# Twelve experts for the first image half during the second half's attention, narrow norm statistics, rotation read from PSUM

## The chip, the cores and the metric

One core of one Trainium2 chip runs the whole kernel. The metric is the device time in microseconds of one execution, the median of several runs.

## The reference

One layer of a vision transformer for 16 images of 96x96: 36 patches and a class token, so 37 tokens of 256 features each.

```python
h = tokens(x)                                        # patches @ W.T + b, class token, positions
a = layernorm(h)
q, k, v = rope(a @ w_q.T), rope(a @ w_k.T), a @ w_v.T      # 16 heads of 16
s = causal(q k / 4 + q rel / 4); p = softmax(s)      # rel: by distance, clipped at 32
h = h + (p v + p rel) @ w_o.T
a = layernorm(h)
c = combine(sigmoid(a @ gate_w.T))                   # 4 of 8 groups, 8 of 32 experts, weights * 2.5
for e in 32 experts: h += c[:, e] * (silu(a wg_e) * (a wu_e)) wd_e
h += shared expert (twice 128 wide, no weight)
```

## The kernel before

The tokens lie along the free axis, transposed: hT is 128 x 2 x 592, two chunks of features by 16 x 37 tokens. They are worked in two halves of 8 images, 296 tokens each (t or g is 0 or 1). All weights and activations are float32; the expert stage splits both into a high part rounded to float32r and a low rest, and multiplies high by high, high by low, and low by high.

Each engine has a queue written out by hand; semaphores with constants order them. The order of a queue is the order of the calls in the code, and a wait at its head holds all that stands behind it.

- **Embedding** (TensorE line 322): six chunks of patches for half 0, then for half 1, in pieces between other work.
- **Norm**: mean (L293) by a matmul with a matrix of 1/256, so that all 128 rows hold it; centre (L581, VectorE); squares (L905, ScalarE); variance (L300, TensorE); root (L909, ScalarE); reciprocal of 128x296 (L587, VectorE). In the first norm query and key are computed from the centred values (L308), and scaled by the reciprocal afterwards (L614). The value's input is normalised by GpSimd (L1121).
- **Rotation**: qk in SBUF, a shuffle of neighbours (L620), a sine product on VectorE (L625), a cosine product on GpSimd (L1113), a sum for queries and one for keys (L633, L635).
- **Attention**: scores of four row strips (L366) in three rounds, copied out of PSUM by ScalarE (L935) and VectorE (L650); turned so that batch and head lie on partitions (L380), four windows of ten queries; softmax of a window on VectorE and ScalarE (L664 to L683, L947, L955); GpSimd writes probabilities by key and by distance (L1139); flips back (L409) with copies by both (L968, L688); contexts (L425), projection (L436), residual (L703). The two halves alternate window by window in every queue.
- **Second norm and routing**: as the first, with a normalised xn (L707), xhi (L981) and xlo (L713); logits (L504), sigmoid (L1058), then the routing on VectorE for all eight tiles of 74 tokens (L801 to L843), one transpose back and a way through DRAM that spreads one expert's weights over 128 rows (cb).
- **Experts**: 34 units of weights (2 shared, 32 routed), each for both halves: 68 units. For a unit TensorE does 12 matmuls of gate and up (L484) and, two experts later, 6 of down (L495) that accumulate in PSUM for the half. ScalarE: silu (L1043), high part (L1049), weight split (L987). VectorE: product (L780), low part (L787), low weights (L720). GpSimd: weighing by cb (L1165), at the start low parts (L1174) and low weights (L1148). Rings of four slots hold weights (wst, whi, wlo) and units; SyncE loads weights two experts ahead (L260) and cb rows (L266).

The steady loop of TensorE is

```python
for t in range(2):
    gate_up(n, slot, t, t, 2 * n + t - 1)
    down(2 * (n - 2) + t, (slot - 2) % RING, (2 * slot + t) % RING, t)
```

ScalarE's functions come in tables; a tiny activation (L914) loads one early.

## Time and profile before

| | us |
|---|---|
| median of 3 runs (283.12 to 284.57) | 283.86 |
| the profiled execution | 284.6 |
| its span, first to last instruction | 282.6 |
| TensorE busy | 256.0 (91%) |
| VectorE, ScalarE, GpSimd busy | 156.0, 116.6, 91.4 |

The span is what the views of the trace show; the execution's own time is 2.0 us longer. A matmul in float32 leaves two records, one in float32r one. "PE" is TensorE's matmuls, "PEld" its weight loads, DVE VectorE, ACT ScalarE, POOL GpSimd, SP SyncE. A group's mean is the duration of one record; matmuls are pipelined, so that consecutive ones start closer together than a mean suggests.

### The profile page before, as it was taken

Reading aid. Unit: us, or ns where it says so; the run is one execution under the profiler, and the core shown is the slowest. Engines: PE = TensorE matmul, PEld = TensorE weight load, DVE = VectorE, ACT = ScalarE, POOL = GpSimd, SP = SyncE. Lnnn points to the kernel's source line nnn. Section 1 sums busy time; section 2 is a strip of 40 time slices with the busy share of each in tenths; the row PEclk is TensorE's granted clock in tenths of the full one; section 3 lists DMA queues with packets and bytes.
Section 4 is the critical chain, followed back from the end, with each engine's and each line's share of the span. In section 5 each row is a group of like instructions: output and inputs, shape, how many; then the busy total and the mean of one; then the engine's idle time right before and its main releaser. Section 6 shows DMA issues by size and latency. Waiting matters only on the chain.

```text
span 282.6 us, 6257 instructions
## 1 busy us (share of the span) xinstructions
PE 256.0 (91%) x2100; PEld 234.6 (83%) x2100; DVE 156.0 (55%) x334; ACT 116.6 (41%) x242; POOL 91.4 (32%) x106
## 2 busy tenths in 40 slices
PE   8996848679599699789999999999999999999994
PEld 6774536667477489779999999999999999999994
DVE  1159295845644748856645455464545455464534
ACT  2010252515455437135545454544545454544430
POOL 5105050232412514135333333323333333333331
PEclk9999886859879979799999999999999999999999
DMA  7940000000022000007846454553635445552002
GB/s 257 359 171 24 27 23 2 18 25 13 25 69 58 0 2 0 1 13 254 254 131 155 140 135 161 128 167 111 173 111 161 135 142 154 130 166 71 15 3 86
DMA packets 13606, 28.75 MB, mean 102 GB/s; under 512 B 1367, under 2 KB 3831, under 8 KB 13591
## 3 DMA queue, kind: packets, MB, share of 16 engines
q1 hardware_dynamic: 11990, 26.39, 31.6%
q10 hardware_dynamic: 1601, 2.16, 2.2%
q8 instruction: 10, 0.16, 0.2%
q14 instruction: 5, 0.04, 0.0%
HBM read 27.26 MB, written 0.68 MB: 99 GB/s over the span
## 4 chain that ended last, share of the span: by engine, by line
PE 79%; DVE 13%; ACT 4%; issue 2%; POOL 1%; DVEq 0%; POOLq 0%
PE ps L484 39%; PE ps L495 19%; PE ps L322 4%; PE ps L392 3%; PE ps L308 3%; PE ps L425 2%; PE ps L409 2%; DVE turned L650 2%; PE ps L380 2%; PE ps L300 1%; DVE rs L587 1%; PE ps L316 1%; PE ps L293 1%; DVE st_mx L670 1%; DVE sc L664 1%
## 5 line engine op out<-in xcount | busy, mean ns | idle before, releaser
L1165 POOL TENSOR_TENSOR ac<-gu,cb 128x296 f32<-128x296 f32 x68 | 58.1, 856 | 112.4 <-DVE gu L780 107.4
L484 PE MATMUL ps<-xhi,whi 128*128 128x296 f32 x272 | 82.7, 304 | 1.8 <-DVE gu L780 1.7
L484 PE MATMUL ps<-xlo,whi 128*128 128x296 f32 x272 | 82.3, 303 | 0.0
L484 PE MATMUL ps<-xhi,wlo 128*128 128x296 f32 x272 | 82.1, 302 | 0.0
L780 DVE TENSOR_TENSOR gu<-sg,ps 128x296 f32<-128x296 f32 x68 | 31.0, 459 | 48.8 <-ACT sg L1043 45.5
L484 PEld LDWEIGHTS ps<-xhi,whi 128*128 128x128 f32 x272 | 52.3, 192 | 3.2 <-issue 3.1
L484 PEld LDWEIGHTS ps<-xlo,whi 128*128 128x128 f32 x272 | 52.5, 193 | 0.1
L484 PEld LDWEIGHTS ps<-xhi,wlo 128*128 128x128 f32 x272 | 52.2, 192 | 0.0
L1043 ACT ACTIVATE sg<-ps 128x296 f32<-128x296 f32 x68 | 28.2, 417 | 56.7 <-PE ps L484 55.7
L720 DVE TENSOR_TENSOR wlo<-wst,whi 128x768 fp32r<-128x768 f32 x30 | 29.4, 981 | 25.2 <-ACT whi L987 25.2
L495 PE MATMUL ps<-ahi,whi 128*128 128x296 f32 x136 | 40.8, 300 | 1.2 <-POOL alo L1174 1.1
L495 PE MATMUL ps<-alo,whi 128*128 128x296 f32 x136 | 40.7, 299 | 0.0
L495 PE MATMUL ps<-ahi,wlo 128*128 128x296 f32 x136 | 40.4, 297 | 0.0
L987 ACT CAST whi<-wst 128x768 fp32r<-128x768 f32 x34 | 28.3, 836 | 25.1 <-PE ps L495 25.1
L1049 ACT CAST ahi<-ac 128x296 fp32r<-128x296 f32 x68 | 29.3, 432 | 7.0 <-POOL ac L1165 7.0
L787 DVE TENSOR_TENSOR alo<-ac,ahi 128x296 fp32r<-128x296 f32 x64 | 30.9, 483 | 0.3 <-ACT ahi L1049 0.2
L495 PEld LDWEIGHTS ps<-ahi,whi 128*128 128x128 f32 x136 | 25.5, 188 | 1.6 <-ACT ahi L1049 1.3
L495 PEld LDWEIGHTS ps<-alo,whi 128*128 128x128 f32 x136 | 25.7, 189 | 0.0
L495 PEld LDWEIGHTS ps<-ahi,wlo 128*128 128x128 f32 x136 | 25.6, 188 | 0.0
L1139 POOL TENSOR_TENSOR yb<-sc,st_inv 128x100 f32<-128x100 f32 (+3 forms) x16 | 8.5, 550 | 26.6 <-DVE st_inv L683 25.0
L409 PE MATMUL ps<-cs,yb 128*74 128x128 f32 x74 | 11.5, 295 | 3.6 <-DVE turned L688 2.8
L409 PEld LDWEIGHTS ps<-cs,yb 128*74 128x74 f32 x74 | 8.2, 124 | 6.8 <-DVE turned L688 4.2
(100 smaller groups left out, 278.5 us busy)
## 6 DMA issues: line engine op xcount, KB each, us to landing
wst<-wexp SPq DMA_DIRECT2D x34, 384.0 KB, 4.0
cb<-combine SPq DMA_DIRECT2D x31, 296.0 KB, 3.7
wat<-wattn SPq DMA_DIRECT2D x4, 256.0 KB, 8.4
em<-emb SPq DMA_DIRECT2D x3, 272.0 KB, 4.2
em<-emb ACTq DMA_DIRECT2D x3, 272.0 KB, 6.3
ve<-rel_v ACTq DMA_DIRECT2D x1, 592.0 KB
out<-oT SPq DMA_DIRECT2D x2, 296.0 KB, 2.4
ve<-vt SPq DMA_DIRECT2D x4, 111.0 KB
```

The lines of the kernel that those rows point to most:

```text
L322: mm = nc.tensor.matmul(ps[:, 4 + 2 * t + m, 0:TP], em[:, c, m * 128:(m + 1) * 128], em[:, c, D + t * TP:D + (t + 1) * TP], start=(c == 0) ...
L409: mm = nc.tensor.transpose(ps[0:PAIR, FLIP_BANKS[g][n % 2], (q % FQ) * 128:(q % FQ + 1) * 128], yb[:, q, 0:PAIR], ident)
L484: mm = nc.tensor.matmul(ps[:, 2 * pair + mat, 0:TH], w[:, slot, a:a + 128], x[:, m, half(t)], start=(k == 0), stop=(k == 3 * MC - 1))
L495: mm = nc.tensor.matmul(ps[:, 4 + 2 * t + m, 0:TH], w[:, slot, a:a + 128], x[:, r, :], start=(start and k == 0), stop=(stop and k == 2), s ...
L720: nc.vector.tensor_tensor(wlo[:, slot, :], wst[:, slot, :], whi[:, slot, :].bitcast(F32), ALU.subtract).then_inc(wlo_ready, 1)
L780: nc.vector.tensor_tensor(gu[:, r, :], sg[:, pair, :], ps[:, 2 * pair + 1, 0:TH], ALU.mult).then_inc(gu_ready, 1)
L787: nc.vector.tensor_tensor(alo[:, r, :], ac[:, r, :], ahi[:, r, :].bitcast(F32), ALU.subtract).then_inc(alo_ready, 1)
L987: nc.scalar.copy(whi[:, slot, :], wst[:, slot, :]).then_inc(whi_ready, 1)
L1043: nc.scalar.activation(sg[:, pair, :], ps[:, 2 * pair, 0:TH], ACT.Silu).then_inc(silu_ready, 1)
L1049: nc.scalar.copy(ahi[:, r, :], ac[:, r, :]).then_inc(ahi_ready, 1)
L1139: nc.gpsimd.tensor_tensor(to, sc[:, c % 2, a:WIN, 0:keys(c)], st_inv[:, c % 2, a:WIN].unsqueeze(2).broadcast_to([128, WIN - a, keys(c)]), ...
L1165: nc.gpsimd.tensor_tensor(ac[:, r, :], gu[:, r if place is None else place, :], cb[:, slot, half(t)], ALU.mult).then_inc(act_ready, 1)
```

## The change

- The first half's attention runs alone. The second half's projections, scores, windows and flips come after it, and between them stand the first half's second norm, its logits and its routing, and units 0 to 3.
- The first NA = 12 experts are done for the first half only, as units 0 to 11, with one pair of PSUM banks for gate and up. Then experts 12 to 33 for both halves (units 12 to 55), and at the end experts 2 to 11 and the two shared ones for the second half (units 56 to 67); their weights are loaded and split a second time. The shared units skip the weighing.
- Routing is done per half, on four tiles, twice.
- Variance lands as 4 strips of 32 rows by 74 tokens, so root and reciprocal are 128x74; four matmuls with a column of the identity spread the result over 128 rows.
- The tables of cosine and sine are multiplied by that result (VectorE), and the rotation reads query and key from PSUM; the sine product is GpSimd's.
- SyncE moves values in 6 transfers a half, the second half's output goes out in two transfers; the constants are loaded behind three chunks of patches; the dummy matmuls that kept the clock up in the middle are gone.

The core of the diff (the lines taken out of the queues are those of the kernel above):

```diff
 HR = NV * L
-WARM_UP, TAIL_FILL = 4, 4
+
+NQ = 4
+RS = 300
+
+WARM_UP = 4
 NE = NSH + E
 RING = 4
 WE = 3 * 2 * 128
+
+
+NA = 12
+LAST = tuple(range(NSH, NA)) + tuple(range(NSH))
+NU = 2 * NE
+NJ = NE + NA
+UC = 2 * NE - NA
+HT = TH // PAIR
 
 C_BIAS = 0
...
+            def variance(k, t):
                 pe.wait_ge(sq_ready, 2 * k + t + 1)
                 for m in range(MC):
-                    mm = nc.tensor.matmul(ps[:, bank, 0:TH], mean_w, xn[:, m, half(t)],
+                    for j in range(NQ):
+                        a = t * TH + j * PAIR
+                        mm = nc.tensor.matmul(ps[32 * j:32 * (j + 1), VAR_BANKS[2 * k + t], 0:PAIR], mean_w[:, 0:32],
+                                              xn[:, m, a:a + PAIR], start=(m == 0), stop=(m == MC - 1),
+                                              skip_group_check=True)
+                mm.then_inc(var_done, 1)
+
+            def spread_rs(k, t):
+                pe.wait_ge(rs_ready, 2 * k + t + 1)
+                for j in range(NQ):
+                    bank = RS_BANKS[2 * k + t] + j // 2
+                    a = RS + (j % 2) * PAIR
+                    mm = nc.tensor.matmul(ps[:, bank, a:a + PAIR], ident[:, 32 * j:32 * j + 1].broadcast_to([128, 128]),
+                                          rs[:, :], start=True, stop=True)
+                mm.then_inc(rsb_done, 1)
+
+            def query_key(t, mat, s):
...
```

SyncE:

```diff
+            move_values(0)
+            for j in range(RING, RING + 2):
+                weights(j, j % RING, j)
+            move_values(1)
+            for j in range(RING + 2, 2 * RING):
+                weights(j, j % RING, j)
+            combined(0)
+            for j in range(NSH + 1, NSH + RING):
+                combine(j % RING, j, half(0), None)
+            for j in range(NSH + RING, NA):
+                combine(j % RING, j, half(0), last_unit(j - RING))
+                weights(j + 2, (j + 2) % RING, j + 2)
+            combined(1)
+            for j in range(NA, NA + 2 + RING):
+                combine(j % RING, j, slice(0, T), last_unit(j - RING))
...
```

TensorE, the order:

```diff
+            query_key(0, 0, 0)
+            variance(0, 0)
+            query_key(0, 0, 1)
+            spread_rs(0, 0)
+            query_key(0, 1, 0)
+            query_key(0, 1, 1)
+            embed(1, em2_in, range(2, KP))
+            scores(0, 0, 0)
+            scores(0, 0, 1)
+            pe.wait_ge(h_ready, 3 * MC)
+            pe.wait_ge(table_ready, 2)
+            pe.wait_ge(rs_copied, 1)
+            mean(0, 1)
+            scores(0, 1, 0)
+            scores(0, 1, 1)
+            scores(0, 2, 0)
+            scores(0, 2, 1)
+            variance(0, 1)
+            turn(0, 0)
+            turn(0, 1)
+            pe.wait_ge(sd_ready, 2)
+            for i in range(NV):
+                values(0, i)
+            turn(0, 2)
+            turn(0, 3)
+            flip(0, 0, 2)
+            query_key(1, 0, 0)
+            query_key(1, 0, 1)
+            pe.wait_ge(v_copied, 2)
+            spread_rs(0, 1)
+            flip(0, 2, NF)
+            context(0, 0)
+            context(0, 1)
+            pe.wait_ge(table_ready, 4)
+            pe.wait_ge(rs_copied, 2)
+            query_key(1, 1, 0)
+            project(0)
+            query_key(1, 1, 1)
+            pe.wait_ge(h2_ready, MC)
+            mean(1, 0)
+            values(1, 0)
+            values(1, 1)
+            variance(1, 0)
+            values(1, 2)
+            spread_rs(1, 0)
+            scores(1, 0, 0)
+            scores(1, 0, 1)
+            logits(0)
+            scores(1, 1, 0)
+            scores(1, 1, 1)
+            scores(1, 2, 0)
+            scores(1, 2, 1)
+            pe.wait_ge(xhi_ready, 1)
+            pe.wait_ge(xlo_ready, 1)
+            pe.wait_ge(v_copied, 4)
+            gate_up(0, 0, 0, 2)
+            turn(1, 0)
+            turn(1, 1)
+            pe.wait_ge(sig_ready, 1)
+            gate_up(1, 1, 0, 4)
+            turn(1, 2)
+            turn(1, 3)
+            flip(1, 0, 2)
+            gate_up(2, 2, 0, 2, 1, 1)
+            flip(1, 2, 6)
+            pe.wait_ge(gu_ready, 2)
+            down(0, 0, 0, 0, start=True)
+            flip(1, 6, NF)
+            down(1, 1, 1, 0)
+            context(1, 0)
+            context(1, 1)
+            gate_up(3, 3, 0, 2, 3, 3)
+            pe.wait_ge(ctx_ready, 2 * MC)
+            def turn_combine(t):
+                pe.wait_ge(comb_ready, t + 1)
+                for i in range(HT):
+                    mm = nc.tensor.transpose(ps[0:E, 7, i * PAIR:(i + 1) * PAIR], g_cw[:, i, :], ident[0:PAIR, 0:PAIR])
+                mm.then_inc(combT_done, 1)
+            turn_combine(0)
+            project(1)
...
+            def early(u):
+                gate_up(u, u % RING, 0, 2, u, u)
+                down(u - 2, (u - 2) % RING, (u - 2) % RING, 0)
+            early(4)
+            pe.wait_ge(h2_ready, 2 * MC)
+            mean(1, 1)
+            early(5)
+            variance(1, 1)
+            early(6)
+            spread_rs(1, 1)
+            pe.wait_ge(xhi_ready, 2)
+            early(7)
+            logits(1)
+            early(8)
+            early(9)
+            turn_combine(1)
+            early(10)
+            early(11)
...
+            for i in range(NA):
+                u, j = UC + i, NE + i
+                gate_up(j, j % RING, 1, 2 * (u % 2), u - 1, u - 1)
+                for _ in range(2 if i < 2 else 1):
+                    down_any(done)
+                    done += 1
+            for u in range(done, NU):
+                down_any(u)
...
```

VectorE:

```diff
+            def tables(t):
+                dve.wait_ge(rsb_done, t + 1)
+                if t:
+                    dve.wait_ge(cos_ready, 2)
+                    dve.wait_ge(sin_ready, 2)
+                for c, to in ((C_COS, cosr), (C_SIN, sinr)):
+                    nc.vector.tensor_tensor(
+                        to[:, :].rearrange("p (a b n) -> p a b n", a=2, n=L),
+                        rs_all(0, t).rearrange("p a (b n) -> p a b n", n=L),
+                        col(c, L).unsqueeze(1).unsqueeze(1).broadcast_to([128, 2, HB // 2, L]),
+                        ALU.mult).then_inc(table_ready, 1)
+            def shuffle(t, mat):
+                dve.wait_ge(qk_done, 2 * t + mat + 1)
+                if t:
+                    dve.wait_ge((qrot_ready, krot_ready)[mat], t)
+                bank = QK_BANKS[t][mat]
+                nc.vector.stream_shuffle(qksw[:, mat, :, :], ps[:, bank:bank + 2, 0:TH], swap).then_inc(shuf_ready, 1)
+            def cosine(t, mat):
+                dve.wait_ge(table_ready, 2 * t + 1)
+                bank = QK_BANKS[t][mat]
+                nc.vector.tensor_tensor(qkc[:, mat, :, :], ps[:, bank:bank + 2, 0:TH],
+                                        cosr[:, :].unsqueeze(1).broadcast_to([128, MC, TH]),
+                                        ALU.mult).then_inc(cos_ready, 1)
...
+            embed(0)
+            centre(0, 0)
+            deviation(0, 0)
+            shuffle(0, 0)
+            tables(0)
+            cosine(0, 0)
+            shuffle(0, 1)
+            cosine(0, 1)
+            rotated_queries(0)
+            spread_even(0)
+            rotated_keys(0)
+            embed(1)
+            score_copy(0, 0, 0)
+            score_copy(0, 0, 1)
+            centre(0, 1)
+            for r in range(1, NR):
+                score_copy(0, r, 0)
+                score_copy(0, r, 1)
+            deviation(0, 1)
+            softmax_top(0, 0)
+            softmax_top(0, 1)
+            softmax_bottom(0, 0)
+            softmax_top(0, 2)
+            softmax_bottom(0, 1)
+            softmax_top(0, 3)
+            softmax_bottom(0, 2)
+            softmax_bottom(0, 3)
+            tables(1)
+            shuffle(1, 0)
+            flip_copy(0, 3)
+            cosine(1, 0)
+            flip_copy(0, 5)
+            flip_copy(0, 7)
+            flip_copy(0, 9)
+            context_add(0, 0)
+            rotated_queries(1)
+            context_add(0, 1)
+            spread_even(1)
+            residual(0)
+            shuffle(1, 1)
+            cosine(1, 1)
+            centre(1, 0)
+            rotated_keys(1)
+            deviation(1, 0)
+            normalise(0)
+            score_copy(1, 0, 0)
+            split_x(0)
+            score_copy(1, 0, 1)
+            for r in range(1, NR):
+                score_copy(1, r, 0)
+                score_copy(1, r, 1)
+            softmax_top(1, 0)
+            softmax_top(1, 1)
+            softmax_bottom(1, 0)
+            softmax_top(1, 2)
+            softmax_bottom(1, 1)
+            softmax_top(1, 3)
+            softmax_bottom(1, 2)
+            softmax_bottom(1, 3)
+            gate_times_up_early(0)
+            gate_times_up_early(1)
+            flip_copy(1, 3)
+            route_groups(0)
+            flip_copy(1, 5)
+            route_masked()
+            flip_copy(1, 7)
+            route_top()
+            flip_copy(1, 9)
+            route_weights(0)
+            context_add(1, 0)
+            context_add(1, 1)
+            gate_times_up_early(2)
+            residual(1)
+            gate_times_up_early(3)
+            centre(1, 1)
+            gate_times_up_early(4)
+            deviation(1, 1)
+            gate_times_up_early(5)
+            normalise(1)
+            split_x(1)
+            gate_times_up_early(6)
+            split_low(8, 0, last_unit(4) + 1)
+            gate_times_up_early(7)
+            route_groups(1)
+            split_low(9, 1, last_unit(5) + 1)
+            route_masked()
+            gate_times_up_early(8)
+            split_low(10, 2, last_unit(6) + 1)
+            route_top()
+            gate_times_up_early(9)
+            route_weights(1)
+            split_low(11, 3, last_unit(7) + 1)
+            gate_times_up_early(10)
+            split_low(12, 0, last_unit(8) + 1)
+            gate_times_up_early(11)
...
```

ScalarE:

```diff
+            def copy_rs(t):
+                act.wait_ge(table_ready, 2 * t + 2)
+                if t:
+                    act.wait_ge(xn_ready, t)
+                nc.scalar.copy(rsw[:, :].rearrange("p (a c) -> p a c", a=2), rs_all(0, t)).then_inc(rs_copied, 1)
...
+            load_table(ACT.Sqrt)
+            squares(0, 0)
+            root(0, 0)
+            copy_rs(0)
+            spread_odd(0)
+            score_copy(0, 0, 0)
+            score_copy(0, 0, 1)
+            score_copy(0, 1, 0)
+            squares(0, 1)
+            score_copy(0, 1, 1)
+            score_copy(0, 2, 0)
+            score_copy(0, 2, 1)
+            root(0, 1)
+            distance_scores(0, 0)
+            load_table(ACT.Exp)
+            distance_scores(0, 1)
+            exponent(0, 0)
+            exponent(0, 1)
+            distance_scores(0, 2)
+            value_copy(0)
+            exponent(0, 2)
+            distance_scores(0, 3)
+            flip_copy(0, 0)
+            flip_copy(0, 1)
+            exponent(0, 3)
+            copy_rs(1)
+            split_high(0, 0)
+            flip_copy(0, 2)
+            flip_copy(0, 4)
+            flip_copy(0, 6)
+            flip_copy(0, 8)
+            split_high(1, 1)
+            context_half(0, 0)
+            context_half(0, 1)
+            load_table(ACT.Sqrt)
+            spread_odd(1)
+            squares(1, 0)
+            root(1, 0)
+            value_copy(1)
+            split_high(2, 2)
+            split_x(0)
+            score_copy(1, 0, 0)
+            score_copy(1, 0, 1)
+            gate_scores(0)
+            for r in range(1, NR):
+                score_copy(1, r, 0)
+                score_copy(1, r, 1)
+            load_table(ACT.Exp)
+            distance_scores(1, 0)
+            distance_scores(1, 1)
+            exponent(1, 0)
+            exponent(1, 1)
+            distance_scores(1, 2)
+            split_high(3, 3)
+            exponent(1, 2)
+            distance_scores(1, 3)
+            flip_copy(1, 0)
+            exponent(1, 3)
+            flip_copy(1, 1)
+            silu(0, 2, 0)
+            silu(1, 4, 1)
+            act_high(0, 0, True)
+            act_high(1, 1, True)
+            flip_copy(1, 2)
+            flip_copy(1, 4)
+            silu(2, 2, 0, 1)
+            split_high(4, 0, 1)
+            flip_copy(1, 6)
+            flip_copy(1, 8)
+            context_half(1, 0)
+            context_half(1, 1)
+            split_high(5, 1, 2)
+            silu(3, 2, 1, 2)
+            combine_copy(0)
+            act.wait_ge(row_done, 1)
+            nc.scalar.copy(cb[:, NSH, 0:TH], ps[:, 6, 0:TH]).then_inc(row_ready, 1)
+            act_high(2, 2)
+            def early(u):
+                silu(u, 2, u % 2, u - 1)
+                split_high(u + 2, (u + 2) % RING, last_unit(u + 2 - RING) + 1)
+                act_high(u - 1, (u - 1) % RING)
+            early(4)
+            squares(1, 1)
+            early(5)
+            root(1, 1)
+            early(6)
+            split_x(1)
+            early(7)
+            gate_scores(1)
+            early(8)
+            early(9)
+            combine_copy(1)
+            early(10)
+            silu(11, 2, 1, 10)
+            act_high(10, 10 % RING)
+            act_high(11, 11 % RING)
...
```

GpSimd:

```diff
+            sine(0, 0)
+            sine(0, 1)
+            normalise(0)
+            pool.wait_ge(y_zero, 1)
+            for c in range(NWIN):
+                probabilities(0, c)
+            sine(1, 0)
+            normalise(1)
+            split_low(0, 0)
+            split_low(1, 1)
+            sine(1, 1)
+            split_low(2, 2)
+            for c in range(NWIN):
+                probabilities(1, c)
+                if c == 0:
+                    split_low(3, 3)
+            for u in range(NSH):
+                act_low(u, gu)
+            split_low(4, 0, 1)
+            for u in range(NSH, NA):
+                if u == NSH:
+                    pool.wait_ge(row_ready, 1)
+                else:
+                    combined(u, u % RING)
+                weigh(u, u % RING, u % RING, 0)
+                act_low(u, ac)
+                if u + 3 < 2 * RING:
+                    split_low(u + 3, (u + 3) % RING, u)
```

## Rows read from the trace of the kernel before

**Rows 1.** The page of the kernel before: granted clock in 40 slices, DVE's split of weights.
```profile
PEclk9999886859879979799999999999999999999999
...
L720 DVE TENSOR_TENSOR wlo<-wst,whi 128x768 fp32r<-128x768 f32 x30 | 29.4, 981 | 25.2 <-ACT whi L987 25.2
```

**Rows 2.** Windows: span, then busy us (x instructions) of PE, PEld, DVE, ACT, POOL, PEclk, DMA.
```profile
0.00:127.40 127.40, 104.49 (x985) 83.36 (x985) 74.60 (x176) 45.15 (x87) 36.81 (x42) 0.87 0.18 60
127.40:278.10 150.70, 150.70 (x1112) 150.70 (x1113) 79.75 (x154) 71.46 (x155) 54.59 (x64) 1.00 0.48 136
```

**Rows 3.** The chain that ended last, steady stage and end (start us, us, what).
```profile
139.00 1.62 PE ps L484 x12
140.62 0.82 PE ps L495 x6
...
274.82 3.29 PE ps L495 x24
278.14 1.28 DVE oT L890 x3
```

**Rows 4.** The chain again, milestones of the front, and a variance step.
```profile
33.69 1.07 PE ps L366 x48
...
75.67 4.17 PE ps L425 x128
...
99.73 3.07 PE ps L484 x12
102.80 1.01 PE ps L300 x4
```

**Rows 5.** Windows of a low-clock stretch, columns as in rows 2.
```profile
75.00:82.00 7.00, 6.35 (x140) 5.67 (x140) 1.85 (x6) 2.40 (x5) 3.27 (x3) 0.51 0.24 79
```

**Rows 6.** Groups by shape, 0 to 135 us, of statistics and rotation (busy us, mean ns, idle before).
```profile
L587 DVE RECIPROCAL rs<-sd 128x296 f32<-128x296 f32 x4 | 8.0, 2000 | 7.2 <-ACT sd L909 7.2
...
L780 DVE TENSOR_TENSOR gu<-sg,ps 128x296 f32<-128x296 f32 x10 | 4.4, 457 | 5.0 <-PE ps L484 3.3 <-ACT sg L1043 1.7
...
L620 DVE STREAM_SHUFFLE qksw<-qk 128x1184 f32<-128x1184 f32 x2 | 3.0, 1482 | 0.0
...
L1121 POOL TENSOR_TENSOR xn<-dT,rs 128x592 f32<-128x592 f32 x2 | 2.9, 1437 | 12.5 <-DVE rs L587 12.5
...
L683 DVE RECIPROCAL st_inv<-st_sum 128x10 f32<-128x10 f32 x8 | 1.7, 217 | 0.3
```

**Rows 7.** Groups by shape, 0 to 135 us, of splits, weighing, copies and table loads.
```profile
L1165 POOL TENSOR_TENSOR ac<-gu,cb 128x296 f32<-128x296 f32 x10 | 8.8, 893 | 20.6 <-DVE gu L780 15.6 <-ACT cb L1074 3.2 <-ACT ahi L1049 1.4
...
L1148 POOL TENSOR_TENSOR wlo<-wst,whi 128x768 fp32r<-128x768 f32 x4 | 7.8, 1956 | 14.3 <-ACT whi L987 14.3
...
L968 ACT COPY turned<-ps 74x512 f32<-74x512 f32 x10 | 5.8, 576 | 3.4 <-PE ps L409 3.2
L987 ACT CAST whi<-wst 128x768 fp32r<-128x768 f32 x7 | 5.7, 830 | 0.9 <-PE ps L495 0.9
...
L914 ACT ACT_TABLE_LOAD x4 | 5.1, 1283 | 5.0 <-issue 5.0
```

**Rows 8.** Timeline of DVE: two low parts of x, first and last step of the routing.
```profile
98.08 1.55 DVE L713 TENSOR_TENSOR xlo<-xn,xhi 128x592 fp32r<-128x592 f32 x1
...
108.51 0.78 DVE L713 TENSOR_TENSOR xlo<-xn,xhi 128x592 fp32r<-128x592 f32 x1 [0.57 <-ACT xhi L981]
109.20 0.41 DVE L801 TENSOR_TENSOR g_sc<-g_s,cs 74x256 f32<-74x256 f32 x1
...
121.94 0.42 DVE L843 TENSOR_TENSOR g_cw<-g_w,g_inv 74x256 f32<-74x256 f32 x1
```

**Rows 9.** Timeline of all engines: a table load, the activation behind it, a wait of PE.
```profile
106.40 1.28 ACT L914 ACT_TABLE_LOAD   x1
...
107.70 0.20 ACT L914 ACTIVATE warm<-cs 128x1 f32<-128x1 f32 x1
...
115.52 0.38 PE L484 MATMUL ps<-xhi,whi 128*128 128x296 f32 x1 [1.74 <-DVE gu L780]
```

954 lines of the change are left out of this document (402 added, 552 removed).

## The prediction

> **What bounds the kernel now.** I read the windows first. TensorE (PE) is busy 150.70 of 150.70 us from 127.4 us on, at full clock, and 104.49 of 127.40 us before that, at a mean clock of 0.87 [rows 2]; the slices show where the clock falls [rows 1]. So there are two stages. In the second, the chain shows one pattern over and over: 12 matmuls of gate and up in 1.62 us, 6 of down in 0.82 us, 2.44 us for one unit (one expert, one image half), and no wait of any kind [rows 3]. Nothing off PE matters there. 68 units are 165.9 us; 150.7 us hold 61.8 of them, so 6.2 units (15.2 us) are done before 127.4 us. In the first stage PE idles 22.9 us. A mean clock of 0.87, with PE at either 1.2 or 2.4 GHz, is 33 us at 1.2; at about 0.85 busy that is 14 us of work done at half speed. PE's own work there, at full clock, is 104.5 - 15.2 - 14 = 75 us. The end is therefore set by 241 us of PE work, 37 us of gaps and low clock ahead of 127.4 us, and 4.5 us behind the last matmul.
>
> The chain's milestones say where the front goes [rows 4]: scores of the first half begin at 33.69, its context at 75.67, the first expert matmul at 99.73 us. The two halves' attention alternate, so each covers the other's latencies, and almost no expert work exists to cover either.
>
> **The change, part by part.** It takes no matmul of the experts away. Its worth is the number of units that PE has done when it becomes saturated, against the time at which that happens.
>
> *Narrow statistics.* A reciprocal of 128x296 takes 2000 ns, one of 128x10 takes 217 ns [rows 6]. 74 columns, on the line between them, give 0.62 us (bounds 0.22 and 2.0). The root shrinks with it. Against that, PE gets a second step: 8 variance matmuls of 32 output rows, about 0.5 us instead of 1.0, and 4 that spread the result, 0.65 us. Both by the rows with records of the same kind: the contexts' 128 in 4.17 us, the wide variance's 4 in 1.01 us [rows 4]; 16 and 8 records lie between 0.5 and 4, and 0.3 and 2. Per norm 1.0 us less of latency, four times; one of the four is at the front, the others go into the walk below.
>
> *Rotation from PSUM.* The first half's query and key no longer wait for the reciprocal and a scaled copy. Walked with the durations of [rows 6]: variance at 15.7, root 16.5, reciprocal 17.2, spread 18.0; DVE's shuffle, two tables (0.46 each, as L780), cosine, shuffle, cosine end at 21.7; POOL's two sines (1.44 each, as L1121) at 22.4; sum, spread and key sum at 23.8; PE finishes the second half's embedding at 24.1. First scores at 24.1 us instead of 33.7: 9.6 us earlier, of which 3.9 us are the second half's projections, moved behind, and 2.0 the reciprocal.
>
> *First half alone.* Score rounds (ACT and DVE copies of 0.6 us between) to 29.8, four windows of softmax, DVE and ACT in turn, to 41.2, flips to 47.9, contexts to 51.4, projection to 54.8, second norm to 62.3, xhi and xlo at 64.7 us. No other half covers it: PE waits 7.0 us here. The largest gap, 3.0 us at 41 to 44, is the flip behind ACT's queue: last exponent, copy of the statistics (which waits for DVE's tables of the second half), a weight split of 0.83 us, and only then the copy that frees the bank.
>
> *Second half between the first experts.* Scores from 61.4, then gate_up 0, turns, gate_up 1, turns, two flips, up to 75.3. Here gate_up 2 waits for the first silu, which on ACT stands behind the last exponent (78.3), a copy and a table load of 1.28 us [rows 7]: PE idles 5.4 us. Then flips, into whose DVE copies the first half's routing is put, contexts to 94.6. Small waits in scores, flips and gate_up 3 add 6.8 us. Routing: eight tiles took DVE from 109.20 to 122.36 us, of which 2.2 are gate products and a wait [rows 8]; 11 us. Four tiles don't halve the fixed part: 6.2 us (5.5 to 8), now twice.
>
> *Units 4 to 11.* POOL does the weighing (0.89), the low part (about as long) and at first a weight split (1.96 [rows 7]) for each unit: 3.7 us against PE's 2.44. The half-0 row is copied at 100.7, so down 2 waits 1.3 us. The second half's norm then runs through the queues: root stands on ACT behind the high part of unit 4, which waits for POOL (109.6), and reloads a table; DVE's reciprocal stands ahead of the gate product that PE needs: 3.1 us at 110 to 113, then 2.6 for normalise and xhi. Routing of the second half waits for its sigmoid (122.8), with a weight split queued behind it on DVE: 3.3 us, and 3.1 us before the turn of the weights. With 1.3 more of small waits this stage idles 14.7 us. ACT's table loads go from 6 to 10.
>
> *DMA.* 12 experts' weights are loaded twice: 12 more of 384 KB, and the last 12 units need one every 2.44 us. Splits of the last 12: freed bank to new weights is a split on ACT (0.83 [rows 7]) and one on DVE (0.98 [rows 1]), 2.1 us with the hand-overs, against 2.44 us of PE work; the cover holds by 0.3 us. If it didn't, each of 12 units would pay. I count nothing. SP's value moves and combine rows are queued as before and land before use.
>
> **The sum.** Work in front: 75 less three fill matmuls and one broadcast, 73; 12 gate_ups of 1.62 and 10 downs of 0.82, 27.7; gaps 3.7 (start) + 7.0 + 5.4 + 6.8 + 14.7 = 37.6. Early units end at 138.3 us. Left are 165.9 - 27.7 = 138.2 us of pure PE work: last matmul at 276.5. Behind it only half an output, in two transfers: 3.4 instead of 4.5 us (rows 3 leave 4.5). Span 279.9. The profiled execution stood 2.0 us above its span, 284.6, and 0.7 above the median of 283.86: 281.2 us. Low clock comes on top. PE fell to 0.51 at 75 to 82 us [rows 5], after a wait. Five gaps of the walk are as long; each could cost 1.5 us, 7.5 in all; nothing if a copy or split ends later anyway. I take 0.3, near the lower end, as behind most of them PE waits for another engine again: **281.5 us**. A measurement of this kernel can tell some 0.5% (1.4 us) from no change.
>
> **Two rules weighed.** ACT's activation of 0.20 us starts at 107.70, right where the load of 1.28 us that began at 106.40 ends [rows 9]; so a load costs 1.28. The Trainium skill, "ScalarE: Activation LUTs", What ACT_TABLE_LOAD costs, adds a drain of 1380 ns to each: three loads on PE's path would give 285.6. The row leaves that no chance. Second, xlo took 1.55 us at 98.08 while POOL worked and 0.78 us at 108.51 when it did not [rows 8]; the stretch of units 4 to 11 has POOL busy 1.7 us of each 2.44.
>
> **Rivals.** (a) *The clock.* All five gaps are followed by 3 us at 1.2 GHz whose work is on the path: +7.5, **289 us**. It decides if the clock of 110 to 137 us has a mean under 0.8. For it: rows 5, and the gap of 1.74 us before 115.52 [rows 9], after which units ran slowly. Against: the absorbed part. Chance 0.25; the slower side. (b) *The queues drain.* DVE's routing and ACT's loads fit into waits that PE has anyway, and half of the 14.7 us is not there: **274 us**, 0.22. For it: gaps of my walk rest on orders in which one late item delays the next, so one early item removes two. Against: POOL's 3.7 us per unit. (c) *POOL and DVE in turn.* If each DVE instruction with both inputs in SBUF waits out a POOL instruction (half of 0.89, eight times in units 8 to 11), +3.4: **284.9 us**, 0.08. That is the shared-pair lock of "SBUF — State Buffer", two separate sides, in the Trainium skill; rows 8 agree for one pair. (d) *It doesn't do what it says*: half 1 arrives so late that the early units only replace the alternation that is lost, 284 us, 0.03.
>
> **How the numbers follow.** The walk (0.42) has a range of its own of 277 to 286: about 0.24 faster, 0.13 same, 0.05 slower. (a) is slower, (b) faster, (c) 0.05 same and 0.03 slower, (d) same. Faster 0.46, same 0.21, slower 0.33. The range 273 to 290 takes in (a) and (b) with their centres and leaves out less than 0.2.
>
> **What would show it.** Right: first scores near 24, xhi of the first half near 63, a PE gap of over 4 us just ahead of the third gate_up with ACT named, unit 11 ending near 138, then 2.44 us a unit to the end. Wrong: saturation before 132 (b); a granted clock under 0.8 from 110 to 137 us (a); DVE routing instructions at twice their time (c); splits naming PE's waits among the last 12 units, which I priced at nothing.

## The result, and the profile after

The change makes the kernel slower: 303.22 us in the median of 5 runs (297.09 to 305.66) beside 284.32 for the kernel before (5 runs, 283.12 to 285.23), a ratio of 1.054 with a 95% interval of 1.046 to 1.061. The prediction was 281.5 us with a range of 273 to 290. The profiled execution of the kernel after took 297.09 us, its span is 295.3. (Medians are of all runs and ratios of the undisturbed ones, and as the slowest runs of the kernel after, at the lowest granted clock, count as disturbed, its ratio of 1.054 is less than 303.22 over 284.32, 1.066.)

The page of the kernel after, its busy times and three of its slices:

```profile
span 295.3 us, 6460 instructions
PE 261.2 (88%) x2172; PEld 239.8 (81%) x2172; DVE 155.5 (53%) x353; ACT 132.2 (45%) x263; POOL 104.0 (35%) x114
PE   8997995799918698678689999999999999999995
DVE  0368537366473932144726645454545454577773
PEclk9999688999966899978599999999999999999999
```

The windows of the kernel after, columns as in [rows 2], cut at first scores, end of half 0's contexts, gate_up 0, end of half 1's contexts, end of unit 11's down (the prediction walked all of these but gate_up 0).

```profile
0.00:25.66 25.66, 22.63 (x100) 16.58 (x101) 11.13 (x19) 3.75 (x6) 9.67 (x11) 1.00 0.63 221
25.66:58.85 33.19, 27.28 (x382) 22.09 (x382) 18.16 (x41) 14.64 (x30) 10.71 (x12) 0.85 0.14 38
58.85:74.74 15.89, 15.35 (x200) 12.07 (x201) 9.94 (x17) 9.92 (x17) 3.26 (x2) 1.00 0.19 51
74.74:105.84 31.10, 20.82 (x257) 18.55 (x254) 18.89 (x67) 13.31 (x26) 9.38 (x12) 0.78 0.06 20
105.84:153.54 47.70, 36.44 (x220) 32.29 (x221) 18.40 (x61) 21.99 (x38) 21.29 (x20) 0.86 0.38 106
153.54:291.80 138.26, 137.99 (x1018) 137.77 (x1017) 78.11 (x147) 68.61 (x147) 49.73 (x57) 1.00 0.52 145
```

The last row answers to the steady stage of [rows 2, 3]: 138.26 us where the prediction had 138.2, PE without a wait, so the twelve units that follow the loop cost nothing extra. Everything was lost ahead of it. The early units end at 153.54 us instead of 138.3. By stages, measured less walked: 25.66 us, not 24.1 (+1.6); 33.19, not 27.3 (+5.9); from there to the end of half 1's contexts 46.99, not 43.2 (+3.8); 47.70, not 43.7 (+4.0). The clock was 0.85 in the second, 0.78 in the later part of the third (74.74 to 105.84), and 0.86 in the fourth.

The timeline of the kernel after shows what such a stage is made of (start us, us, engine, line, operation, tiles; in brackets the idle time before it and who ended it). First TensorE at 35 us and at the third gate_up:

```profile
35.07 4.87 PE L454 MATMUL ps<-wat,xn 128*111 128x256 f32 x12
39.77 1.45 PE L442 MATMUL ps<-cs,turned 74*128 74x74 f32 x20
89.77 0.59 PE L526 MATMUL ps<-xhi,whi 128*128 128x296 f32 x1 [7.43 <-ACT sg L1195]
```

The values matmuls took 4.87 us without waiting for anything, 2.79 in a run at full clock (below); the turn behind them, and with it the third softmax window, came some 2 us later. Then ScalarE and VectorE around unit 6:

```profile
121.17 1.28 ACT L1106 ACT_TABLE_LOAD   x1
122.47 0.32 ACT L1106 ACTIVATE sd<-ps,cs 128x74 f32<-128x74 f32 x1
122.81 1.28 ACT L1195 ACT_TABLE_LOAD   x1
124.10 0.42 ACT L1195 ACTIVATE sg<-ps 128x296 f32<-128x296 f32 x1
```

```profile
122.82 0.62 DVE L733 RECIPROCAL rs<-sd 128x74 f32<-128x74 f32 x1 [5.24 <-ACT sd L1106]
123.36 0.40 DVE L880 TENSOR_TENSOR gu<-sg,ps 128x296 f32<-128x296 f32 x1
```

The product for unit 5 (L880) had its inputs since unit 5's matmuls ended at 118.72; it stood behind the reciprocal, and TensorE waited 2.77 us for it at 123.81. The reciprocal itself takes the 0.62 us that was interpolated.

### The profile page after: what moved, and what is told of

It is laid out like the page before. It is cut to its first block, busy times and chain, and to the rows that moved or that the text cites. A ratio compares the mean times of both kernels' runs of the same rounds, so it can differ in the third digit from the quotient of the medians.

```text
span 295.3 us, 6460 instructions
## 1 busy us (share of the span) xinstructions
PE 261.2 (88%) x2172; PEld 239.8 (81%) x2172; DVE 155.5 (53%) x353; ACT 132.2 (45%) x263; POOL 104.0 (35%) x114
## 4 chain that ended last, share of the span: by engine, by line
PE 50%; DVE 3%; issue 1%; ACT 0%; POOL 0%; ACTq 0%; POOLq 0%
PE ps L526 33%; PE ps L537 17%; DVE wlo L872 1%; PE ps L509 1%; POOL alo L1401 0%; DVE gu L880 0%; ACT ahi L1204 0%; DVE oT L1085 0%; DVE g_rep L939 0%; PE ps L632 0%; DVE g_grep L925 0%; ACT sg L1195 0%; DVE g_top L936 0%; DVE g_gm L927 0%; DVE g_mk L929 0%
## 5 line engine op out<-in xcount | busy, mean ns | idle before, releaser
L526 PE MATMUL ps<-xhi,whi 128*128 128x296 f32 x272 | 84.1, 309 | 15.2 <-ACT sg L1195 7.4
L1393 POOL TENSOR_TENSOR ac<-gu,cb 128x296 f32<-128x296 f32 x64 | 56.7, 886 | 98.5 <-DVE gu L880 85.3
L1189 ACT CAST whi<-wst 128x768 fp32r<-128x768 f32 x46 | 38.4, 834 | 41.3 <-PE ps L537 41.3
L872 DVE TENSOR_TENSOR wlo<-wst,whi 128x768 fp32r<-128x768 f32 x38 | 37.5, 987 | 28.6 <-ACT whi L1189 28.5
L880 DVE TENSOR_TENSOR gu<-sg,ps 128x296 f32<-128x296 f32 x68 | 30.9, 458 | 38.3 <-PE ps L526 30.6
L1195 ACT ACTIVATE sg<-ps 128x296 f32<-128x296 f32 x68 | 28.2, 417 | 41.8 <-PE ps L526 40.7
L537 PE MATMUL ps<-ahi,whi 128*128 128x296 f32 x136 | 42.3, 311 | 2.4 <-POOL alo L1401 2.1
L537 PE MATMUL ps<-ahi,wlo 128*128 128x296 f32 x136 | 41.8, 307 | 0.0
L1204 ACT CAST ahi<-ac 128x296 fp32r<-128x296 f32 x64 | 27.6, 432 | 5.2 <-POOL ac L1393 5.2
L537 PEld LDWEIGHTS ps<-ahi,whi 128*128 128x128 f32 x136 | 26.6, 196 | 3.0 <-ACT ahi L1204 1.7
L893 DVE TENSOR_TENSOR alo<-ac,ahi 128x296 fp32r<-128x296 f32 x54 | 25.4, 471 | 0.1
L1377 POOL TENSOR_TENSOR yb<-sc,st_inv 128x100 f32<-128x100 f32 (+3 forms) x16 | 8.4, 550 | 32.9 <-DVE st_inv L834 32.9
L1385 POOL TENSOR_TENSOR wlo<-wst,whi 128x768 fp32r<-128x768 f32 x8 | 14.7, 1832 | 11.0 <-ACT whi L1189 11.0
```

Of the source, the lines that this page charges most:

```text
L526: mm = nc.tensor.matmul(ps[:, bank + mat, 0:TH], w[:, slot, a:a + 128], x[:, m, half(t)], start=(k == 0), stop=(k == 3 * MC - 1))
L537: mm = nc.tensor.matmul(ps[:, 4 + 2 * t + m, 0:TH], w[:, slot, a:a + 128], x[:, r, :], start=(start and k == 0), stop=(stop and k == 2), s ...
L872: nc.vector.tensor_tensor(wlo[:, slot, :], wst[:, slot, :], whi[:, slot, :].bitcast(F32), ALU.subtract).then_inc(wlo_ready, 1)
L880: nc.vector.tensor_tensor(gu[:, r, :], sg[:, p, :], ps[:, bank + 1, 0:TH], ALU.mult).then_inc(gu_ready, 1)
L893: nc.vector.tensor_tensor(alo[:, r, :], x[:, r, :], ahi[:, r, :].bitcast(F32), ALU.subtract).then_inc(alo_ready, 1)
L1189: nc.scalar.copy(whi[:, slot, :], wst[:, slot, :]).then_inc(whi_ready, 1)
```

## The experiments

**The clock.** 76 matmuls of zeros stand in TensorE's waits, into banks that no engine reads at that time.

```
  variance(0, 1)
+ fill(8, 7)
  turn(0, 0)
...
  flip(0, 2, 4)
+ pe.wait_ge(sum_ready, window(0, 3) + 1)
+ fill(10, 5)
  flip(0, 4, NF)
...
+ fill(28, 3).then_inc(fill_done, 1)
  gate_up(2, 2, 0, 2, 1, 1)
...
+ fill(4, 1)
  flip(1, NF - 1, NF)
...
  gate_up(u, u % RING, 0, 2, u, u)
+ if u > 4:
+     fill(3, 6)
...
  pe.wait_ge(h2_ready, 2 * MC)
+ pe.wait_ge(row_ready, 1)
  mean(1, 1)
...
  spread_rs(1, 1)
+ fill(5, 6)
```

fill(n, bank) is n matmuls of zeros, 128 columns each; silu of unit 0 waits for fill_done, since it reads the bank's neighbour and its product the bank.

> Some 75 matmuls of zeros, 128 columns wide, are put where TensorE waits in the front: 8 before the first turn of half 0, 10 in the wait before its flips, 28 in the 7.4 us before gate_up 2, 4 before the last flip, 3 in each unit from 5 to 11 and 5 before the xhi wait. If the low clock is what made the front long, the mean granted clock of 25.66 to 153.5 us rises from about 0.84 to above 0.95, the steps that now take 4.7 us (values of half 0) and 3.3 us (gate_up 2) take about 2.4 and 1.9, unit 11's last matmul ends 6 to 9 us earlier than 153.5, the time is 288 to 291 us and the runs lie within 1.5 us of each other. The rival, that the chain of copies, softmax and splits sets the pace: the clock rises but the front ends within 2 us of 153.5, or later by the 2 to 4 us of the zeros that don't fit into waits, time 295 to 301.

Measured: 292.95 us in the median (290.83 to 295.30), ratio 1.035 (1.023 to 1.046). The profiled run of 290.83:

```profile
26.00:55.21 29.21, 26.57 (x418) 22.83 (x418) 17.70 (x41) 14.62 (x30) 10.71 (x12) 1.00 0.13 39
55.21:71.12 15.91, 15.36 (x201) 12.07 (x200) 10.39 (x18) 9.91 (x17) 3.27 (x2) 1.00 0.22 59
71.12:99.51 28.39, 24.84 (x321) 23.02 (x318) 18.91 (x67) 13.32 (x26) 9.40 (x12) 1.00 0.06 22
99.51:147.26 47.75, 39.78 (x274) 35.86 (x273) 18.50 (x61) 21.80 (x38) 21.06 (x20) 0.93 0.37 98
```

At full clock half 0 takes 29.21 us instead of 33.19 and half 1 28.39 instead of 31.10. The early units end 6.3 us earlier. The clock is one cause, shown. The last of the four stages, at 0.93, did not shorten (47.75 for 47.70), but 26 of the zeros stand in it. The median lies above the expected 288 to 291 us, and the spread is 4.5 us, not 1.5.

**The routing.** Both top-k are left out.

```
- routed(nc.vector.tensor_tensor(g_sc[:, :, :], g_s[:, :, :],
...
- routed(nc.vector.tensor_scalar(g_inv[:, :], g_inv[:, :], SCALE, None, ALU.mult))
+ nc.vector.tensor_scalar(g_cw[:, :, :], g_s[:, :, :], SCALE / TOPK, None, ALU.mult)
```

> The top-k of both halves is left out: each half's weights are the sigmoids times one constant, one operation on VectorE instead of some 50, so the output differs from the reference by the routing. If the routing between the flip copies of half 1 and behind the sigmoid of the second half holds up TensorE, both stretches shorten: flips end 2 to 3 us earlier (the 1.86 us wait at 98.7 goes), and in units 8 to 10 the waits of 1.07, 1.20 and 1.34 us go; together 4 to 7 us, time 290 to 293. The rival, that TensorE then waits for something else at the same places (ScalarE's silu and split, GpSimd's alo): 0 to 2 us.

Measured: 289.21 us (286.47 to 290.80), ratio 1.018 (1.009 to 1.027). In its profile gate_up 0 to half 1's contexts takes 28.16 us, not 31.10, and the units behind 44.12, not 47.70: 6.5 us, in the range given. The medians differ by more (289.21 lies below the 290 to 293 expected), with clock in them: the other three runs had 0.953 to 0.958, the profiled one 0.935, as the kernel after had in its profile (0.936).

The same cut in the kernel before:

> The kernel before without its top-k (weights are the sigmoids times one constant; the output differs by the routing). In the kernel after the same cut gave about 10 us by the medians and 6 us by the profiles. If the change made the routing dearer by standing it twice in the queue, the same cut gives less here: 2 to 4 us (the wait of 1.74 us ahead of the gate_ups at 115.5 and the 1.14 us behind the transposes). The rival, that the routing costs both kernels alike: 6 to 10 us.

Measured: 279.94 us (278.72 to 280.93) beside 284.42, ratio 0.988 (0.982 to 0.994), 3.4 us by the ratio. So the cut is worth 3.4% in the changed kernel (1.054 to 1.018, some of it clock) and 1.2% in the old one: about twice as much for two routings as for one. So routing per half is dearer; that this comes from the copies and weight splits queued between its steps is likely, not shown.

**The gap at gate_up 2.**

```
  split_high(3, 3)
+ load_table(ACT.Silu)
+ silu(0, 2, 0)
+ silu(1, 4, 1)
+ load_table(ACT.Exp)
  exponent(1, 2)
```

> silu of units 0 and 1 moves ahead of the exponent of window 2 in half 1, with a table load for Silu and one back for Exp (1.28 us each) in front and behind, and their product on VectorE ahead of window 3's softmax. If gate_up 2 waited 7.4 us only for its place in ScalarE's order, it now starts at about 84 and the gap falls to 2 us; the softmax chain starts 2 to 3 us later, so the flips end 0 to 1 us later than now plus what gate_up 2 no longer takes behind the chain (1.9 to 3.3 us): 0 to 3 us faster than the kernel after, 294 to 297. The rival, that the softmax chain of half 1 is the path and gate_up 2 fills only idle time: 2 to 3 us slower, 299 to 300.

Measured: 300.25 us (293.56 to 301.89, 4 runs), ratio 1.062 (1.054 to 1.070): not faster, as the rival had it. In the profile the gap of 7.43 us is gone (1.01 us is left), yet scores to contexts of half 1 take 34.30 us at clock 0.83, beside 37.00 in the kernel after and 34.28 (65.23 to 99.51) with the zeros. The 7.4 us were for the most part a hole of the softmax chain, which gate_up 2 happened to stand behind; filled, it pays less than 3 us in that stretch and nothing that the runs can tell.

**Experts behind the attention.** gate_ups 0 to 3 and downs 0 and 1 go behind half 1's contexts, with their silus, products and splits.

```
- gate_up(0, 0, 0, 2)
  turn(1, 0)
  turn(1, 1)
- gate_up(1, 1, 0, 4)
...
- gate_up(2, 2, 0, 2, 1, 1)
...
  context(1, 1)
+ gate_up(0, 0, 0, 2)
+ gate_up(1, 1, 0, 4)
+ gate_up(2, 2, 0, 2, 1, 1)
+ down(0, 0, 0, 0, start=True)
  gate_up(3, 3, 0, 2, 3, 3)
+ down(1, 1, 1, 0)
```

> gate_ups 0 to 3 and downs 0 and 1 leave half 1's attention and run one after the other behind its contexts. They are 4 x 1.9 + 2 x 1.0 = 9.6 us of TensorE at full clock. If they filled waits of the attention where they stand, putting them behind it costs most of the 9.6 us less one table load and less the low-clock excess: 4 to 8 us slower than the kernel after, 301 to 305. The rival, that they fill little because the chain waits for them (the copies and splits they bring stand in ScalarE's, VectorE's and GpSimd's queues): within 2 us of the kernel after, and contexts of half 1 end at 96 to 98 instead of 105.8.

Measured: 298.23 us (295.74 to 303.86), ratio 1.045 (1.038 to 1.053): not slower than the change as it is (1.054), against the 301 to 305 us expected; the contexts end later than the rival's 96 to 98. Its profile:

```profile
76.75:100.00 23.25, 16.24 (x206) 12.61 (x206) 16.23 (x64) 9.86 (x20) 5.99 (x9) 0.63 0.05 18
100.00:154.74 54.74, 43.88 (x268) 40.05 (x269) 19.60 (x63) 24.80 (x44) 24.55 (x23) 0.85 0.36 95
```

Without the experts half 1 takes 30.0 us from its scores (70.03) to its contexts (100.00), 7.0 less than with gate_ups 0 to 2 and two downs inside, which are 7.7 us of work at full clock (3 of 1.9, 2 of 1.0). So hardly any of what the change was to hide was hidden: the experts-inside version pays for it nearly in full, though at a higher clock (0.78 against 0.63).

**The order in the queues.**

```
  gate_times_up_early(4)
+ gate_times_up_early(5)
  deviation(1, 1)
- gate_times_up_early(5)
...
- split_high(0, 0)
  flip_copy(0, 2)
  flip_copy(0, 4)
+ split_high(0, 0)
```

and GpSimd's split of expert 3 behind half 1's softmax; copy_rs(1) goes behind flip copy 2 as well.

> The kernel after with three instructions moved in their queues and nothing else: the product of unit 5 ahead of the second half's reciprocal on VectorE, the first weight split of ScalarE behind two more flip copies of half 0, the split of expert 3 on GpSimd behind the softmax of half 1. If the waits are made by the order of the queues, the 2.77 us wait of gate_up 6 falls to about 0.5, the 3.23 us wait before the flips of half 0 by 1 us, and the subtraction of window 2 goes back from 1.85 to 0.45 us: 3 to 5 us faster than the kernel after, 292 to 297. The rival, that each wait only moves to the next instruction: within 1.5 us of it, 298 to 302.

Measured: 290.69 us (284.93 to 293.99, 4 runs, no ratio), every run below all 11 of the kernel after (296.70 to 305.66). The profile is of its slowest run, 293.99: the 2.77 us wait is gone, that of the flips of half 0 is 1.43 instead of 3.23, the one before g_cw grew from 1.34 to 3.31. This run's front up to unit 11:

```profile
0.00:150.44 150.44, 122.24 (x1154) 101.31 (x1155) 76.29 (x204) 63.48 (x117) 53.57 (x57) 0.89 0.29 90
```

The kernel after had 122.52 us of TensorE there in 153.54. So at nearly the same clock the order gives 3.1 us, the low end of what I gave it, and all of it is waits. The medians lie 9.5 to 12.5 us apart; the faster runs had more clock (284.93 us at 0.970, 289.85 at 0.953), and no trace of them is kept, so why they had it is open.

**Again, and all together.**

> The kernel after, unchanged, again beside the others of this group, since its runs lay 9 us apart where those of before lie 2 to 3 apart. If the spread comes from the low clock that falls into a front whose steps wait for each other, the new runs spread over 6 us or more again and the time goes down as the mean granted clock goes up (about 2.5 us for 0.01, as in the first runs); median 298 to 304. The rival, that the first runs were disturbed: median and spread near the kernel before's, 296 to 298.

Measured, the kernel after again: 300.20 us (296.70 to 304.99, 6 runs), ratio 1.054 (1.048 to 1.060). The result stands, and so does its spread: 304.99 us at a mean clock of 0.899, 300.3 at 0.926, 296.7 at 0.936, 2.2 us for each 0.01 across these three.

> The kernel after with the zeros of the first experiment, the three moved instructions of the order experiment, and the second half's transposes of its routing one unit later. If clock and queue order are separate causes their gains add: 6 to 8 us from the clock and 5 to 8 us from the order, of which 1 to 3 us overlap, plus 1 to 2 us for the transposes: 283 to 289, mean clock above 0.97, runs within 4 us. The rival, that both act on the same waits: no better than the order alone, 289 to 291. In no case is it expected faster than the kernel before with the new norm and rotation (280.3), since the second half's attention stays on its own (30 us for its scores to contexts).

The zeros, the three moves, and the second half's transposes behind unit 10 instead of unit 9: 283.44 us in the median of 10 (283.10 to 291.51) beside 283.64, ratio 1.004 (0.999 to 1.009). Six runs lie at 283.10 to 283.46 us with a granted clock of 1.00 throughout, three at 287.4 with 0.982, one at 291.51 with 0.964: two equal steps of 4.1 us and 0.018 of clock. That these are one and two stretches of low clock is inferred; no trace of the slower runs is kept. Page and windows of the run of 283.10:

```profile
PE 264.3 (94%) x2324; PEld 245.7 (87%) x2324; DVE 154.7 (55%) x353; ACT 131.9 (47%) x263; POOL 104.5 (37%) x114
PEclk9999999999999999999999999999999999999999
```

```profile
25.65:54.09 28.44, 26.25 (x418) 22.80 (x418) 17.66 (x41) 14.61 (x30) 10.80 (x12) 1.00 0.12 33
54.09:70.00 15.91, 15.37 (x202) 12.07 (x201) 10.52 (x18) 9.94 (x17) 3.27 (x2) 1.00 0.26 77
70.00:97.70 27.70, 24.54 (x320) 22.99 (x317) 17.51 (x67) 13.35 (x26) 9.39 (x12) 1.00 0.06 20
97.70:139.55 41.85, 36.83 (x280) 33.00 (x273) 19.32 (x61) 21.50 (x38) 21.55 (x20) 1.00 0.34 92
139.55:277.81 138.26, 137.99 (x1017) 137.77 (x1017) 77.68 (x147) 68.81 (x147) 49.84 (x57) 1.00 0.53 153
```

The early units end at 139.55 us; the walk had 138.3. All 14.0 us of difference to the kernel after are regained, 4.7 up to gate_up 0, 3.4 in half 1, 5.9 in units 3 to 11. What each cause gave shows in TensorE's front up to unit 11, first of the kernel after, then with the zeros alone, then with zeros and moves; behind each of the latter two stands the part of the zeros in it:

```profile
0.00:153.54 153.54, 122.52 (x1154) 101.59 (x1155) 76.53 (x204) 63.61 (x117) 54.30 (x57) 0.88 0.29 87
0.00:147.26 147.26, 129.41 (x1306) 110.47 (x1307) 76.61 (x204) 63.41 (x117) 54.09 (x57) 0.98 0.29 89
0.00:147.26 147.26, 20.36 (x152) 19.38 (x152) 0.98 0.29 89
0.00:139.55 139.55, 125.67 (x1306) 107.49 (x1307) 76.14 (x204) 63.15 (x117) 54.68 (x57) 1.00 0.29 88
0.00:139.55 139.55, 19.05 (x152) 18.06 (x152) 1.00 0.29 88
```

| | front | the kernel's own matmuls | waits, zeros counted as waits |
|---|---|---|---|
| the prediction's walk | 138.3 | 100.7 | 37.6 |
| kernel after | 153.5 | 122.5 | 31.0 |
| the order alone, low clock | 150.4 | 122.2 | 28.2 |
| zeros alone | 147.3 | 109.1 | 38.2 |
| zeros, moves, transposes | 139.6 | 106.6 | 32.9 |

The zeros took 13.5 us off the matmuls and gave 7.2 back in waits. The moves, with the transposes, then took 5.3 us of waits and, with the last of the low clock, 2.4 of matmuls. Clock and order are two causes. Their gains in the profiles, 6.3 and 3.1 us alone and 14.0 together with the transposes, do not simply add: part of the order's gain appears only with the clock up.

**The other two parts alone.** The kernel before with its order of halves and experts, but statistics on four strips, and rotation from PSUM (with the order of first loads that belongs to it). It keeps two of the dummy matmuls of the middle that the change took out, and the whole score rounds and value moves of the kernel before.

```
  scores(0, 0)
- query_key(1, 1)
+ mean(0, 1)
  scores(0, 1)
+ query_key(1, 0, 0)
+ query_key(1, 0, 1)
+ variance(0, 1)
  scores(0, 2)
+ spread_rs(0, 1)
  turn(0, 0)
+ query_key(1, 1, 0)
+ query_key(1, 1, 1)
  values(0)
  turn(0, 1)
  scores(1, 0)
...
  project(1, 0)
+ spread_rs(1, 0)
```

> The kernel before with its order kept (both halves' attention interleaved, no expert ahead, one routing for both halves) and only the other two parts of the change: statistics on 4 strips of 74 columns and the rotation from PSUM, with the order of the first loads that belongs to them. If the loss of the kernel after comes from the first half standing alone and the early experts, this one is not slower than before: first scores at about 25.7 instead of 33.7, of which the waits for copies in the interleaved stretch give 2 to 5 us to the end, and 1 us less in the wait of 2.33 us ahead of mean(1): 278 to 282. The rival, that the new norm and rotation themselves cost (more instructions on VectorE and GpSimd, more matmuls): 284 to 290.

Measured: 280.29 us in the median of 10 (278.57 to 284.07) beside 284.42 (19 runs), ratio 0.988 (0.984 to 0.992). Small, but clear of noise: it beats both kernels.

```profile
0.00:25.72 25.72, 22.95 (x100) 16.97 (x101) 11.13 (x19) 3.75 (x6) 9.68 (x11) 1.00 0.64 221
25.72:89.55 63.83, 52.03 (x762) 41.72 (x762) 37.40 (x83) 27.21 (x57) 16.39 (x21) 0.81 0.09 30
89.55:121.91 32.36, 26.44 (x202) 23.40 (x201) 20.97 (x81) 14.23 (x27) 11.38 (x12) 1.00 0.01 4
121.91:273.00 151.09, 151.09 (x1116) 151.09 (x1116) 79.92 (x155) 71.49 (x155) 54.56 (x64) 1.00 0.46 135
```

The fronts can be compared at the same point of work. This kernel has 151.09 us of pure work left at 121.91, the kernel after 138.26 at 153.54; at 134.7 us this one stands where the other stands at 153.54. So the early experts and the halves on their own (with the split score rounds and the dummies left out, which were not tested singly) cost 18.8 us of front. Up to that point TensorE stood idle 20.5 us here and 31.0 in the kernel after, so 10.5 of the 18.8 are waits that the alternating halves don't have, and the rest is longer matmuls, mostly low clock. The spans differ by 18.2, of which 4.2 remain with clock and order mended (281.3 beside 277.1).

> The kernel before with the narrow statistics in the second layer norms alone: root and reciprocal on 74 columns, four matmuls that spread the result, normalise from PSUM. VectorE's reciprocal falls from 2.00 to 0.62 us and the wait of TensorE for residual and xlo (2.33 us ahead of mean) shortens by about 1 us, the spread matmuls (1.0 us each) fall into waits: 0.5 to 1.5 us faster than before. The rival, that what the reciprocal saves the spread gives back: within 0.5 us of before.

Measured: 284.81 us (282.51 to 285.67), ratio 1.001 (0.998 to 1.005), no gain. Its VectorE shows why:

```profile
92.91 0.60 DVE L617 RECIPROCAL rs<-sd 128x74 f32<-128x74 f32 x1
96.19 0.77 DVE L739 TENSOR_TENSOR xn<-dT,ps 128x592 f32<-128x592 f32 x1 [2.68 <-PE ps L327]
```

The short reciprocal ends at 93.51, but the spread that it now needs stands behind the projection of half 1 in TensorE's queue. That new wait took the 1.4 us back. In the kernel with both parts the same wait is 2.68 us too. So was it the rotation that gained? Putting the spread first:

> The kernel before's order with the new norm and rotation, without zeros, and the spread matmuls of the second norm's first half moved ahead of its neighbour, the projection of half 1. In the earlier kernel VectorE's normalise waited 2.68 us for them with the reciprocal long done, so the narrow statistics gave nothing there. If that order hid their gain, xlo and the first gate_up come 0.5 to 1 us earlier: 279 to 280, ratio to before 0.984 to 0.986. The rival, that the projection and the residual behind it are the path and not the normalise: 280 to 281, ratio 0.987 to 0.990.

Measured: 280.86 us (277.90 to 282.46, 6 runs) beside 284.93, ratio 0.981 (0.976 to 0.985). The wait fell from 2.68 to 1.87 us, but the interval touches that of the kernel without the move (0.984 to 0.992) and the median isn't lower: inconclusive. Zeros in three waits of the same order:

> The kernel before's order with new norm and rotation and 24 matmuls of zeros in three waits of the stretch 41 to 61 us, where the granted clock was 0.53 (43 to 60 us). If the low clock costs there as it did in the kernel after, that stretch runs at above 0.9 and the attention ends 2 to 5 us earlier: 275 to 279. The rival, that the copies and softmax of the interleaved halves set the pace and TensorE has slack at either clock: 279.5 to 281.5.

Measured: 279.24 us (278.46 to 282.19, 4 runs), ratio 0.985 (0.980 to 0.990), beside 0.988 (0.984 to 0.992) without them: no difference that the runs can tell. In the profile the clock fell ahead of the first zeros and the eight took 1.95 us and 3.78 us in two places; 43 to 60 us stood at 0.80 instead of 0.53. Two runs without a trace reached a mean clock of 0.975 and took 278.46 and 278.47 us; without zeros 278.57 and 278.59 were reached at 0.951. So here more clock bought next to nothing, unlike in the kernel after.

## Why the prediction was wrong

**What held.** The steady stage (138.26 for 138.2), the tail (3.5 for 3.4), the first scores within 1.6 us, the reciprocal (0.62), the table load, the norm between the halves (10.0 us from half 0's last context at 58.85 to half 1's first scores at 68.84, as walked from 51.4 to 61.4), the last twelve units' splits at nothing, and the named waits in their places with their engines: copies in front of the flips (3.23 for 3.0), silu at gate_up 2 (7.43 for 5.4), reciprocal ahead of the product (2.77 for 3.1), routing in units 8 to 10 (1.07, 1.20 and 1.34 for 3.3 and 3.1).

**The step that failed is the term for the low clock**: "I take 0.3, near the lower end, as behind most of them PE waits for another engine again", out of 0 to 7.5. The kernel's own matmuls took 122.5 us of the front against 106.6 at full clock: the low clock made them 15.9 us longer, twice the upper bound. The prediction had the size at hand: it read 14 us of it in the front of the kernel before, took them out to get its 75 us of work, and put 0.3 back. Absorption exists but is partial: with the zeros alone waits took back 7.2 of 13.5 us, about half and not nearly all. In the walk each half has one chain, so a step of TensorE at 1.2 GHz (values 4.87 us; 2.79 in the run with full clock) delays the softmax that TensorE then waits for. The values step had no long gap ahead of it, so counting five gaps was the wrong count as well. Rival (a) had the cause but not its place: its test, a mean under 0.8 from 110 to 137 us, read 0.87, while 25.66 to 58.85 and 74.74 to 105.84 stood at 0.85 and 0.78.

**Two other terms missed and nearly cancelled.** The waits were not longer than walked but shorter: 31.0 us, not 37.6, and in units 4 to 11 11.3, not 14.7 (a part of what rival (b) expected, without its saving); only gate_up 2 waited clearly longer. The matmuls at full clock were 106.6 us, not 100.7. So that the run with zeros and moves ends its early units at 139.55 where the walk had 138.3 is partly luck: 5.9 us too little work against 4.7 us too much waiting, in a kernel with other queues. The order alone was not run at full clock, so how the 14.0 us split between clock and order stays open.

**A comparison was missing.** The prediction gave the change one sum. The early experts by themselves were never priced against the kernel before with the other two parts, and that was where the sign lay: the two small parts gain 1.2%, the large one loses 6.7% (1.054 over 0.988). Rival (d), "the early units only replace the alternation that is lost", comes closest to what the runs show at full clock (283.4, ratio 1.004), and even there they replace it less than fully, as the two small parts without them stand at 0.988; it had a chance of 0.03. The waits say the same: 20.5 us with alternating halves, 31.0 with the experts in their place.

**The lock of rival (c)** shows, but not where (c) had it. (Half of 0.89, eight times, is also 3.6 and not 3.4.) In units 8 to 11 its sign is absent: the routing's comparison of 32 columns takes 0.35 us there. It is in half 1's attention, VectorE first, then GpSimd, in the kernel after:

```profile
81.73 1.85 DVE L823 TENSOR_TENSOR sc<-sc,st_mx 128x280 f32<-128x280 f32 x1
98.11 1.37 DVE L927 TENSOR_TENSOR g_gm<-g_grep,g_gs 74x32 f32<-74x32 f32 x1
```

```profile
81.47 1.81 POOL L1385 TENSOR_TENSOR wlo<-wst,whi 128x768 fp32r<-128x768 f32 x1 [0.81 <-ACT whi L1189]
97.63 1.81 POOL L1385 TENSOR_TENSOR wlo<-wst,whi 128x768 fp32r<-128x768 f32 x1 [5.37 <-ACT whi L1189]
```

Both VectorE operations read two operands from SBUF and end 0.30 and 0.04 us behind GpSimd's split. With the split moved, the subtraction of 280 columns takes 0.45 us again. The Trainium skill, "SBUF — State Buffer", two separate sides, says that such a pair holds the shared port one instruction at a time; these rows agree, 1.4 us once in the softmax and 1.0 in the routing. The first was on the path: with the split moved the wait at gate_up 2 fell from 7.43 to 6.02 us. Behind the second TensorE waited 1.86 us for the copy queued next; what it cost there was not tested.

## What to carry to other kernels

Before work is pulled forward into the waits of another stage, take what already covers those waits (here the other half's attention) out of the sum, and price the bare reordering by itself. Where a sum counts TensorE's work at full clock, carry the low clock that the old kernel's profile shows over into the new sum, unless something is named that removes it. Where a stage is one chain through several engines, read the granted clock of each of its steps. Every moved product, copy or split has a place in a queue: look at what is ready and stands behind something that is not.

## What the runs showed of the hardware

A table load on ScalarE costs 1.28 us and no more here: in the experiment on silu the activation behind it started at 78.38 us after a load from 77.09, and at 80.51 after one from 79.22. Against the 1380 ns of drain that the Trainium skill ("ScalarE: Activation LUTs", What ACT_TABLE_LOAD costs) adds to each switch, none of these rows has one, and ahead of the loads in the kernel after none shows either: the one at 122.81 began 0.02 us behind the activation of 122.47. TensorE's clock also fell where its records show little idle time: in the kernel after it ran mostly scores (32 rows of weights, 74 columns) from 25.66 to 31.90 us at 1.00 with waits of 0.3 us at most, the clock was 0.67 from 31.90 to 33.50 and 0.50 up to 35.07, and the values matmuls from 35.07 ran at a mean of 0.55. One and the same kernel, that with zeros and moves, comes out at 283.1, 287.4 or 291.5 us, at mean clocks of 1.00, 0.982 and 0.964.
